# Routed experts in tiles of 512 rows instead of 256, with the 192 channels cut as 128 + 64; text rows loaded by GpSimd; four semaphores joined

### What does this kernel compute?

```python
h = tok(x, W)                                   # (64, 196, 192): patches of 22 x 22 x 3 times W
h = concat([h, txt], axis=1)                    # (64, 228, 192)
h = h + attention(layernorm(h))                 # 12 heads of 16, 4 groups of patches, 8 shared rows
x = layernorm(h).reshape(-1, 192)               # 14,592 rows
scores = sigmoid(x @ router_w.T)                # 8 experts
idx = top_k(scores + balance_bias, 2)           # two experts a row
tw = scores[idx] / (sum(scores[idx]) + 1e-20)
routed = sum over the two experts e of tw[e] * (square(relu(x @ w1[e])) @ w2[e])
out = h + square(relu(x @ w_fc_sh)) @ w_proj_sh + routed
```

### Which lines change?

A tile of the routed stage holds 512 slots. The 192 channels are cut as 128 + 64. In the up product the 64-row rest of the rows' high and low parts stands on the two halves of one 128-partition tile, against the weight's rest loaded twice, so five products take the place of six for each part of the output. In the down product the rest of blocks n - 1 and n stands on partitions 0 to 63 and 64 to 127. Rows, weights and results have three buffers, the transposed rows and the hidden layer's PSUM tile one; the evacuation of the result is shared by VectorE and ScalarE; the loop is unrolled. In the embedding the text rows are loaded through GpSimd's queue at its start, and the store of the zero rows comes one round later. Four semaphores go: three chains of neighbouring steps, one in the embedding and two in the attention, now count on one semaphore each; the first is shown here.

```diff
...
-SLOTS = 256
+SLOTS = 512
...
                 sp.dma_start(pat[i][:, :, :], patches[k * RING + i, :, :, :]).then_inc(pat_in[i], 16)
                 if isinstance(k, int) and k == i == 0:
                     load_w(1)
-                if isinstance(k, int) and k == 0 and i == RING - 1:
-                    load_rest()
+                if isinstance(k, int) and k == 1 and i == 0:
+                    sp.wait_ge(zpad_set, 1)
+                    sp.dma_start(seq.rearrange("b (g r) c -> (b g) r c", g=2)[:, 126:128, :], zpad[:, :, :]).then_inc(rest_out, 16)
...
-            def load_rest():
-                for gg in range(2):
-                    sp.dma_start(words[B * gg:B * gg + B, :, 0:CH], txt.rearrange("b (u g) c -> g b u c", g=2)[gg, :, :, :]).then_inc(words_in, 16)
-                sp.wait_ge(zpad_set, 1)
-                sp.dma_start(seq.rearrange("b (g r) c -> (b g) r c", g=2)[:, 126:128, :], zpad[:, :, :]).then_inc(rest_out, 16)
...
+            for gg in range(2):
+                pool.dma_start(words[B * gg:B * gg + B, :, 0:CH], txt.rearrange("b (u g) c -> g b u c", g=2)[gg, :, :, :]).then_inc(words_in, 16)
...
-                pool.tensor_tensor(vare[:, :], mv[:, :, 1], eps[:, 0:n], ALU.add).then_inc(ln_var, 1)
-                pool.wait_ge(ln_var, turn_)
-                pool.tensor_tensor(of[:, :, CH + 1], vare[:, :], mhalf[:, 0:n], ALU.pow).then_inc(ln_rstd, 1)
-                pool.wait_ge(ln_rstd, turn_)
-                pool.tensor_tensor(mr[:, :], mv[:, :, 0], of[:, :, CH + 1], ALU.mult).then_inc(ln_mr, 1)
-                pool.wait_ge(ln_mr, turn_)
+                pool.tensor_tensor(vare[:, :], mv[:, :, 1], eps[:, 0:n], ALU.add).then_inc(ln_chain, 1)
+                pool.wait_ge(ln_chain, 3 * turn_ - 2)
+                pool.tensor_tensor(of[:, :, CH + 1], vare[:, :], mhalf[:, 0:n], ALU.pow).then_inc(ln_chain, 1)
+                pool.wait_ge(ln_chain, 3 * turn_ - 1)
+                pool.tensor_tensor(mr[:, :], mv[:, :, 0], of[:, :, CH + 1], ALU.mult).then_inc(ln_chain, 1)
+                pool.wait_ge(ln_chain, 3 * turn_)
...
-    R, I = 4, SLOTS // 128
+    R, I = 3, SLOTS // 128
+    A, H = 128, CH - 128
     I32 = mybir.dt.int32
...
+        w = [sb(f"w_x{i}", [128, 4, CH]) for i in range(R)]
+        w_high = [sb(f"w_high_x{i}", [128, 2, CH], F32R) for i in range(2)]
+        w_low = [sb(f"w_low_x{i}", [128, 2, CH], F32R) for i in range(2)]
+        dest = [sb(f"dest{i}", [128, I], I32) for i in range(2 * R)]
+        xT_high = [sb(f"xT_high_x{i}", [128, 2, SLOTS], F32R) for i in range(2)]
+        xT_low = [sb(f"xT_low_x{i}", [128, SLOTS], F32R) for i in range(2)]
+        relu_a, relu_b = sb("relu_a", [128, SLOTS]), sb("relu_b", [128, I // 2, 128])
+        hT_a = [sb(f"hT_a{i}", [128, SLOTS]) for i in range(2)]
+        hT_b = [sb(f"hT_b{i}", [128, I // 2, 128]) for i in range(2)]
+        tp = pb("tp_x", [128, 2, SLOTS])
+        hp = pb("hp_x", [128, 2, SLOTS])
+        yp = [pb(f"yp_x{i}", [128, 2, 512]) for i in range(2)]
+        block_of = lambda i, n: yp[i][:, n % 2, 256 * (n // 2):256 * (n // 2) + CH]
...
+            for t in range(NT):
+                pool.wait_ge(dest_ready, t + 1)
+                pool.wait_ge(y_first, t + 1)
+                pool.wait_ge(y_second, t + 1)
                 for n in range(I):
...
+                    pool.indirect_dma_start(y_rows, bass.IndirectOffsetOnAxis(ap=dest[t % (2 * R)][:, n:n + 1], axis=0),
+                                            y[t % R][:, n, :], None).then_inc(y_st[t % R], 16)
...
+            for t in range(NT):
+                row = sp.value_load(tile_i[0:1, 0, t:t + 1], min_val=0, max_val=rows_max)
                 wait(sp, x_tr, t + 1 - R)
                 wait(sp, dest_ready, t + 1 - R)
...
+                sp.dma_start(x[t % R][:, :, :], slots[bass.ds(row, SLOTS), :].rearrange("(p i) c -> p i c", i=I)).then_inc(x_in[t % R], 16)
+                e = sp.value_load(tile_i[0:1, 1, t:t + 1], min_val=0, max_val=E - 1)
                 wait(sp, dn_mm, t + 1 - R)
...
+                sp.dma_start(w[t % R][:, :, :], w_experts[bass.ds(e, 1), :, :, :].rearrange("o p k n -> (o p) k n")).then_inc(w_in[t % R], 16)
         @block.tensor
         def _(pe):
...
+            def transpose_x(t):
+                pe.wait_ge(x_in[t % R], 16 * (t // R + 1))
+                wait(pe, x_parts, t)
+                for n in range(I):
+                    pe.transpose(tp[:, 0, n * 128:(n + 1) * 128], x[t % R][:, n, 0:A], ident[:, :])
+                for n in range(I):
+                    last = pe.transpose(tp[0:H, 1, n * 128:(n + 1) * 128], x[t % R][:, n, A:CH], ident[:, :])
+                last.then_inc(x_tr, 1)
+
+            def up(t):
+                i = t % 2
+                pe.wait_ge(x_parts, t + 1)
+                pe.wait_ge(w_parts, t + 1)
+                xa, xb, xl = xT_high[i][:, 0, :], xT_high[i][:, 1, :], xT_low[i][:, :]
+                for m, (cols, done, free) in enumerate(((slice(0, A), up_a, sq_a), (slice(A, CH), up_b, sq_b))):
+                    wait(pe, free, t)
+                    a_high, b_high, a_low, b_low = w_high[i][:, 0, cols], w_high[i][:, 1, cols], w_low[i][:, 0, cols], w_low[i][0:H, 1, cols]
+                    to = hp[0:cols.stop - cols.start, m, :]
+                    for n, (wp, xp) in enumerate(((a_high, xa), (a_low, xa), (a_high, xl), (b_high, xb), (b_low, xb[0:H, :]))):
+                        last = pe.matmul(to, wp, xp, start=(n == 0), stop=(n == 4))
+                    last.then_inc(done, 1)
+
+            def down(t):
+                i = t % 2
+                wait(pe, y_first, t - 1)
+                wait(pe, y_second, t - 1)
+                pe.wait_ge(sq_a, t + 1)
+                for n in range(I):
+                    pe.matmul(block_of(i, n), hT_a[i][:, n * 128:(n + 1) * 128], w[t % R][:, 2, :], start=True, stop=False)
+                    if n == 1:
+                        pe.wait_ge(sq_b, t + 1)
+                    if n % 2:
+                        for m in (n - 1, n):
+                            half = slice(H * (m % 2), H * (m % 2) + H)
+                            last = pe.matmul(block_of(i, m), hT_b[i][half, m // 2, :], w[t % R][half, 3, :], start=False, stop=True)
+                last.then_inc(dn_mm, 1)
+
+            pe.wait_ge(tp_set, 1)
+            for t in range(-2, NT):
+                if is_tile(t + 2):
+                    transpose_x(t + 2)
+                if is_tile(t + 1):
+                    up(t + 1)
+                if is_tile(t):
+                    down(t)
         @block.vector
         def _(dve):
...
+            def take(t):
+                dve.wait_ge(dn_mm, t + 1)
+                wait(dve, y_st[t % R], 16 * I * (t // R))
+                dve.tensor_copy(y[t % R][:, 0:2, :], yp[t % 2][:, :, 0:CH]).then_inc(y_first, 1)
+
+            dve.memset(tp[H:128, 1, :], 0.0).then_inc(tp_set, 1)
+            for t in range(-2, NT + 1):
+                if is_tile(t - 1):
+                    take(t - 1)
+                if is_tile(t + 2):
+                    i, r, d = t % 2, (t + 2) % R, (t + 2) % (2 * R)
                     dve.wait_ge(x_high, t + 3)
...
+                    dve.tensor_tensor(xT_low[i][:, :], tp[:, 0, :], xT_high[i][:, 0, :], ALU.subtract)
+                    dve.tensor_tensor(xT_high[i][H:128, 1, :], tp[0:H, 1, :], xT_high[i][0:H, 1, :], ALU.subtract).then_inc(x_parts, 1)
                     dve.wait_ge(w_high_done, t + 3)
...
+                    dve.tensor_tensor(w_low[i][:, 0, :], w[r][:, 0, :], w_high[i][:, 0, :], ALU.subtract)
+                    dve.tensor_tensor(w_low[i][0:H, 1, :], w[r][0:H, 1, :], w_high[i][0:H, 1, :], ALU.subtract).then_inc(w_parts, 1)
+                    wait(dve, y_st[r], 16 * I * ((t + 2) // R - 1))
+                    dve.scalar_tensor_tensor(dest[d][:, :], x[r][:, :, CH + 1], texp[:, t + 2:t + 3], x[r][:, :, CH],
+                                             ALU.not_equal, ALU.add).then_inc(dest_ready, 1)
+                if is_tile(t + 1):
+                    i = (t + 1) % 2
                     dve.wait_ge(relu_ev, t + 2)
                     wait(dve, dn_mm, t)
...
+                    dve.tensor_tensor(hT_a[i][:, :], relu_a[:, :], hp[:, 0, :], ALU.mult).then_inc(sq_a, 1)
         @block.scalar
         def _(act):
...
+            for t in range(-2, NT + 1):
+                if is_tile(t - 1):
+                    act.wait_ge(y_first, t)
+                    act.activation(y[(t - 1) % R][:, 2:4, :], yp[(t - 1) % 2][:, :, 256:256 + CH], ACT.Copy).then_inc(y_second, 1)
+                if is_tile(t + 2):
+                    i = t % 2
                     act.wait_ge(x_tr, t + 3)
...
+                    wait(act, up_b, t + 1)
+                    act.activation(xT_high[i][:, :, :], tp[:, :, :], ACT.Copy).then_inc(x_high, 1)
+                    act.wait_ge(w_in[(t + 2) % R], 16 * ((t + 2) // R + 1))
```

(132 more changed lines are left out.)

### What does the profiler show before the change?

The page is one execution under the profiler, slowest core; times in us unless marked ns, Lnnn a source line. Parts: engine busy times, 40 slices in busy tenths (PEclk is TensorE's granted clock), DMA queues, the critical chain, the costliest instruction groups (busy, mean ns, idle before and its releaser), DMA issues. The chain is left out here.

```text
span 1809.0 us, 52146 instructions
## 1 busy us (share of the span) xinstructions
PE 1656.5 (92%) x17620; PEld 1542.5 (85%) x17620; DVE 1412.2 (78%) x4208; ACT 1023.5 (57%) x1941; POOL 968.2 (54%) x1293
## 2 busy tenths in 40 slices
PE   5689999978999999999999999749999999969998
PEld 5689999967888888888888888549999999958887
DVE  3578888856888888888888888648888888838888
ACT  2334434427777777777777777324555555425554
POOL 1267777753555665565566556536666666631110
PEclk9899999989999999999999999669999999979999
DMA  7777777721333222222222222257777777759996
GB/s 158 233 231 274 272 225 268 251 77 27 87 96 97 85 83 84 82 85 84 83 82 85 84 83 80 70 156 218 219 217 219 222 218 221 217 172 290 297 288 223
DMA packets 170381, 295.86 MB, mean 164 GB/s; under 512 B 39917, under 2 KB 121242, under 8 KB 170092
## 3 DMA queue, kind: packets, MB, share of 16 engines
q1 hardware_dynamic: 136972, 219.47, 41.4%
q0 software_dynamic: 27200, 62.24, 10.6%
q10 hardware_dynamic: 6048, 12.00, 1.8%
HBM read 194.46 MB, written 99.16 MB: 162 GB/s over the span
## 5 line engine op out<-in xcount | busy, mean ns | idle before, releaser
L146 PE MATMUL emb_ps<-w_tok_parts,pat_high 121*128 121x384 f32 x1176 | 346.1, 367 | 38.5 <-DVE pat_low L178 38.2
L1013 POOL DMA_INDIRECT y_rows_dram<-y_x,dest_i x244 | 234.4, 961 | 170.0 <-DVE y_x L1084 127.9
L527 POOL DMA_INDIRECT slots_dram<-x,posi x256 | 254.3, 993 | 132.5 <-issue 132.2
L148 PE MATMUL emb_ps<-w_tok_parts,pat_low 121*128 121x192 f32 x1176 | 298.3, 254 | 0.0
L234 ACT ACTIVATE pat_high<-pat 121x1536 fp32r<-121x1536 f32 x98 | 145.9, 1488 | 211.8 <-DMA pat<-patches 207.1
L146 PEld LDWEIGHTS emb_ps<-w_tok_parts,pat_high 121*128 121x128 f32 x1176 | 226.0, 192 | 41.6 <-issue 21.7
L148 PEld LDWEIGHTS emb_ps<-w_tok_parts,pat_low 121*128 121x128 f32 x1176 | 229.7, 195 | 0.0
L178 DVE TENSOR_TENSOR pat_low<-pat,pat_high 121x1536 fp32r<-121x1536 f32 x98 | 172.3, 1758 | 45.4 <-ACT pat_high L234 43.8
L206 POOL TENSOR_TENSOR vare_one<-mv_one,eps 128x1 f32<-128x1 f32 x98 | 118.8, 1212 | 117.6 <-DVE mv_one L172 117.5
L1073 PE MATMUL yp_x<-w_x,hT_x 96*128 96x192 f32 x976 | 178.5, 326 | 0.1
L1115 ACT ACTIVATE xT_high_x<-tp_x 96x512 fp32r<-96x512 f32 x122 | 72.5, 594 | 167.0 <-PE tp_x L1054 167.0
(11 more groups left out here) (222 smaller groups left out, 4612.9 us busy)
## 6 DMA issues: line engine op xcount, KB each, us to landing
pat<-patches SPq DMA_DIRECT2D x98, 726.0 KB
w_x<-w_experts SPq DMA_DIRECT2D x122, 288.0 KB
x_x<-slots_dram SPq DMA_DIRECT2D x122, 194.0 KB, 2.5
y_c<-y_rows_dram SPq DMA_DIRECT2D x38, 576.0 KB, 6.3
h_sb<-seq_dram SPq DMA_DIRECT2D x64, 194.0 KB, 2.5
x_c<-x_dram POOLq DMA_DIRECT2D x38, 288.0 KB, 5.8
hs_c<-h_dram SPq DMA_DIRECT2D x38, 288.0 KB, 4.2
out_dram<-hs_c ACTq DMA_DIRECT2D x38, 288.0 KB, 3.7
```

Source lines behind the costliest of these rows:

```text
L146: pe.matmul(ps[i][:, :, :].rearrange("p a c -> p (a c)"), high[i][:, t, :], w_parts[:, t, :, :].rearrange("p a c -> p (a c)"), start=(t == ...
L148: last = pe.matmul(ps[i][:, 0, :], low[i][:, t, :], w_parts[:, t, 0, :], start=False, stop=(t == kt - 1))
L527: pool.indirect_dma_start(slots, bass.IndirectOffsetOnAxis(ap=posi[i % 2][:, n, t:t + 1], axis=0), x2[i][:, t, 0:ROW], None).then_inc(sent ...
L1013: pool.indirect_dma_start(y_rows, bass.IndirectOffsetOnAxis(ap=dest_i[c % R][:, n:n + 1], axis=0), y[c % R][:, n, :], None).then_inc(y_st[ ...
```

### How long did it take before?

| | before |
|---|---|
| time, median of 3 runs | 1810.16 us (1807.47 to 1812.49) |
| profiled execution's own time | 1810.58 us |
| its span in the trace | 1809.0 us |
| PE busy | 1656.5 us (92%) |
| DVE busy | 1412.2 us (78%) |
| ACT busy | 1023.5 us (57%) |
| POOL busy | 968.2 us (54%) |
| DMA moved | 295.86 MB, mean 164 GB/s |

### What happened to the run time?

Slower: a run takes 2.9% more time than it did.

The changed kernel is slower: 1863.33 us, median of 4 runs (1861.76 to 1865.55), beside 1811.33 us for the kernel before (4 runs), a ratio of 1.029 with a 95% interval of 1.0258 to 1.0322. The forecast was 1782 us, between 1760 and 1806.

What follows compares the result with a forecast made beforehand. TensorE was taken to bound the routed stage: 65 tiles x 5.4 us = 351 us against 382, a gain of 31 us, less 3 us for padding, fill and drain, text load perhaps 2 either way; predicted 1782 us, between 1760 and 1806.

Steps and rivals of the forecast that it cites:

- TensorE's work a tile: Routed stage: transposes 1.0 us, up products 2.3, down product 1.9 to 2.5; 5.2 to 5.8 us a tile, 5.4 taken.
- The overlap of the 64-row pairs: Down product: adjacent 64-row products on opposite array halves overlap, as in attention; 1.9 us instead of 2.5.
- "no overlap" case: Down product: all sixteen instructions run in turn, 2.5 us, leaving a routed tile of 5.8 us.
- break-even tile of 5.9 us: Routed stage: with 65 tiles replacing 122, a new tile must take under 5.9 us to gain anything.
- GpSimd's floor: Routed stage: a second floor from four scatters starting 1.26 us apart, 5.04 us a tile.
- The strongest way to a slower kernel: Routed stage: three buffers make weights late and stall TensorE; 6.1 us a tile, 1826 us; any slower result had chance 0.08.
- The two ends of the stage: Routed stage: doubled padding written before it and longer fill and drain of first and last tiles cost 3 us.
- The text load: Start-up: moving the text load to another queue is worth perhaps 2 us either way.
- the joined semaphores: Semaphore chains joined in the change: they keep every dependency, so they were put at nothing.

### Why was the prediction wrong?

The main cause of the measured time is that TensorE stops at each change between products of 128 rows and products of 64 rows, 0.15 to 0.20 us each time and eight times in a tile: a tile took 6.53 us where 5.4 was forecast. The same instructions in another order show it: with two changes fewer the kernel took 1842.31 us instead of 1863.33, with four fewer 1824.03. With six fewer, two by order and four by filling up with zeros, it took 1814.86 us, where the kernel before takes 1811.33.

- **The step that failed** is TensorE's work a tile. The forecast added up rates of transposes, up and down products read in the kernel before, 5.2 us with overlap, and took 5.4; measured were 6.53. The products by themselves came as forecast: transposes 0.83 us (1.0 forecast), ten up products at a steady 0.235 us (2.3 forecast for ten), the down product's steady spacings 1.92 us (1.9). What was put at nothing is going between 128 rows and 64: 0.64 us in the up product and 0.83 in the down product, 1.47 together; the transposes and the 0.2 that the forecast had added to its 5.2 took some of it back. The kernel before could not show it: its tile goes between 128 and 96 rows, and its loads pass both changes at the steady spacing, without a bracket. From the first tile's transposes to the last one's the stage was forecast 31 us shorter and came 36.1 longer, which is 67 of the 81 us between forecast and result.
- **The overlap of the 64-row pairs** was forecast from the attention stage and is real: four weight loads in 0.30 us against 0.62. It saves 4 x 0.16 us a tile, and the four changes that stand in the down product cost 0.83. The forecast's "no overlap" case, 5.8 us a tile, was meant as the worst one; what held was overlap and a longer tile all the same.
- **A break-even tile of 5.9 us**, from 65 tiles with 33,280 rows, was right as a rough measure: 6.53 lies above it and the kernel is slower; with two changes a tile took 5.83 us and the kernel came out equal. It left out the ends of the stage.
- **GpSimd's floor** of 5.04 us a tile, four scatters 1.26 us apart, was no limit in the steady part: the scatters stand 1.27 us apart, and GpSimd waited for results 58 times between 1215 and 1615 us, in nearly every tile. It sets the stage's end, as below.
- **The strongest way to a slower kernel**, weights late by three buffers instead of four, was forecast at 6.1 us a tile and 1826 us (1828 by the forecast's own terms). It is not what happened. The weights did come late, and ScalarE waited for them 60 times and 88.4 us in all between 1215 and 1615 us, where it waited once, 1.1 us, in the kernel before between 1215 and 1560. But this did not reach TensorE, which waited 0.2 us in all for rows and never for weights or their split, and asking for the rows a tile earlier left the time at 1863.71 us. Late rows stood second in line: with two changes left, TensorE waited 0.33 us a tile for them, and asking for them earlier then gave 13 us.
- **The two ends of the stage** were put at 3 us and are mis-sized too, by some 13 us, most of the rest of the 81. The start came 3.9 us later; two fills of the padding's template grew from 2.65 to 5.2 us, and their two images took 3.3 us longer. From the last transposes to those of the next stage 33.5 us passed instead of 21.0, as eight scatters 1.27 us apart follow the last products. This stays without the stops: with two changes left it was still 32.2 us, 11.2 more than before, where first to last transposes had become 8.7 us shorter than before.
- **The text load** was put at 2 us either way: the first product of the embedding starts 3.7 us later and the last 1.2 us earlier. As the last product moves between 380.9 and 390.4 us among traces with the same embedding code, what the load's move is worth is not shown. That the joined semaphores do nothing was not tried apart.

### What carries over to other kernels?

Rates of single products don't always add up to a tile that alternates between shapes: read a spacing across each kind of change that the new tile has, or give it a term of its own. In these traces going between 128 and 64 rows cost time, and between 128 and 96 none. Where 64-row products must stand among 128-row ones, put them together, or fill them up with zeros if they cost the same columns. When one limit goes, look at what waits next: here the order of two loads was worth nothing until the stops were gone, and 13 us after. And count the ends of a stage when its tiles grow: here the drain alone took 12.5 us more, where 3 was forecast for both ends.

### What did the runs show of the hardware that was not expected?

A change of the row count between 128 and 64 stopped TensorE for 0.15 to 0.20 us, and the profile put the idle time down to "issue", with TensorE counted as 100% busy over the stretch (400 of 400 us between 1215 and 1615). The Trainium skill, "TensorEngine Tiling (Array Packing)", Tiling Modes, Key Properties, states that changing the tiling mode, and not just the tile, drains TensorE; for going between 128 and 64 rows the trace agrees, with these 0.15 to 0.20 us.

Not every change of shape stopped it. A change between 128 and 64 output columns at 128 rows showed no stop: the transposes went from 128 to 64 columns at 1405.36 us without a bracket. Nor did a change between 128 rows and a count above 64. The kernel before went from 96 to 128 rows and back in each tile without a bracket, and in its attention stage the weight loads went between 128 and 65 rows at their steady 0.16 us apart (timeline):

```profile
806.63 0.35 PEld L588 LDWEIGHTS pw<-wproj_sb,oT 65*128 65x128 f32 x2
806.96 0.35 PEld L587 LDWEIGHTS pw<-wproj_sb,oT 128*128 128x128 f32 x2
807.28 0.35 PEld L588 LDWEIGHTS pw<-wproj_sb,oT 65*128 65x128 f32 x2
```

Two loads of text rows held SyncE's queue for 27.4 us in the kernel before, from 10.7 us on; on GpSimd they took 1.8 us to issue. The embedding's last product started only 1.2 us earlier, less than it moves between traces with the same embedding code.
